# Routed experts carried in the steps of the selective scan, with new slot orders in the head inputs and the column softmax

### What is the reference?

```python
xn = layernorm(x)
# layer 0, first branch: selective scan, 256 channels, 16 states
dA = exp(dt[..., None] * A)
hstate = hstate * dA + (dt * x)[..., None] * B
y = einsum('bdn,bn->bd', hstate, C) + x * D_skip
hidden = xn + (y * silu(z)) @ out_proj
mamba = hidden + (silu(rms(hidden) @ gate) * (rms(hidden) @ up)) @ down
# layer 0, second branch
moe = sum(w[e] * (silu(xn @ wg[e]) * (xn @ wu[e])) @ wd[e] for e in experts) + shared(xn)
x = x + mamba + moe
# layer 3
A = softmax(Q @ K.T, axis=queries)
```

### What was edited?

In layer 0 the routing moves ahead of `mamba`, and `scan_with_experts` takes the place of `selective_scan` and of the routed part of `moe`. It works on 8 segments of 512 tokens; the 16 states are unrolled, and with state n of a segment goes expert pair n of the same tokens, one block. PE adds gate, up, weight and down to its stream. ACT makes the sigmoid of the gate from three activations of the table that the decays use (exp, ln, exp) and copies gate and up out of PSUM. POOL multiplies gate with the sigmoid and then with up. DVE multiplies with the routing weight two blocks later. Each segment's sum of the experts goes over dt, whose columns are no longer needed. The tile x is scratch meanwhile and is loaded again afterwards; `add_in_place` adds the experts and hidden to it. The shared expert becomes a fifth block of the feed-forward with xn as its source.

In `head_inputs` the buffers grow (a from 4 to 6, time from 4 to 5) and the slots of ACT, DVE and POOL get other orders and lags. In `column_softmax_sums` a side projection is made in pieces over three tiles (one, one and two of its four matmuls), ACT copies it out in the last of these, DVE collects one unit later, and the clearing of q and k at the start is cut to the rows that need it and shared with POOL.

```diff
-        y_ps = sc.ps("y_ps", [128, 2, SEG])
-        b_ready, c_ready, b_used = sc.sem("b_ready"), sc.sem("c_ready"), sc.sem("b_used")
...
+        dtx, gate_sb, sig, hid = (scratch[:, 2 * i * CH:2 * (i + 1) * CH].rearrange("p (k c) -> p k c", c=CH) for i in range(4))
+        carry = sc.sb("carry", [128, 2 * D_STATE])
+        c_sb = sc.sb("c_sb", [128, CH])
+        b_ps, c_ps, y_ps = sc.ps("b_ps", [128, CH]), sc.ps("c_ps", [128, CH]), sc.ps("y_ps", [128, 2, CH])
+        g_ps, u_ps, w_ps, o_ps = (sc.ps(n, [128, CH]) for n in ("g_ps", "u_ps", "w_ps", "o_ps"))
...
+                def gate(g, n):
+                    wait(pe, gate_taken, blk(g, n) * 2 + 2)
+                    wait(pe, up_taken, blk(g, n) + 1)
+                    pe.matmul(g_ps[:, :], W["gate"][:, n * 128:(n + 1) * 128], xn[:, now(g)], start=True, stop=True)
+                    pe.matmul(u_ps[:, :], W["up"][:, n * 128:(n + 1) * 128], xn[:, now(g)], start=True, stop=True).then_inc(gate_ready, 1)
+                def factors(g, n):
+                    wait(pe, hid_done, blk(g, n) + 2)
+                    pe.matmul(w_ps[:, :], sel[:, n * 128:(n + 1) * 128], wT[:, now(g)], start=True, stop=True).then_inc(factors_ready, 1)
+                def down(g, n):
+                    wait(pe, hid_done, blk(g, n) + 3)
+                    if n == 0:
+                        wait(pe, out_free, g + 1)
+                    pe.matmul(o_ps[:, :], W["down"][:, n * 128:(n + 1) * 128], hid[:, n % 2, :], start=(n == 0),
+                              stop=(n == NE - 1)).then_inc(down_done, 1)
+                def emit(g):
+                    spread(g, 0)
+                    for n in range(NE):
+                        if known(g, n, 1):
+                            add_up(*at(g, n, 1))
+                        if n + 1 < NE:
+                            spread(g, n + 1)
+                        if known(g, n, 2):
+                            factors(*at(g, n, 2))
+                        gate(g, n)
+                        if known(g, n, 3):
+                            down(*at(g, n, 3))
...
+                def sigmoid(g, n):
+                    wait(act, gate_ready, blk(g, n) + 1)
+                    wait(act, hid_done, blk(g, n) + 1)
+                    act.activation(sig[:, n % 2, :], g_ps[:, :], ACT.Exp, scale=-1.0).then_inc(gate_taken, 1)
+                    act.activation(gate_sb[:, n % 2, :], g_ps[:, :], ACT.Copy).then_inc(gate_taken, 1)
+                    wait(act, up_done, blk(g, n) + 1)
+                    act.activation(up_sb[:, :], u_ps[:, :], ACT.Copy).then_inc(up_taken, 1)
+                    wait(act, gate_taken, blk(g, n) * 2 + 4)
+                    act.activation(sig[:, n % 2, :], sig[:, n % 2, :], ACT.Ln, bias=1.0).then_inc(logged, 1)
+                    wait(act, logged, blk(g, n) + 1)
+                    act.activation(sig[:, n % 2, :], sig[:, n % 2, :], ACT.Exp, scale=-1.0).then_inc(sig_done, 1)
...
+                def silu(g, n):
+                    lasting(sig_done, blk(g, n) + 1)
+                    pool.tensor_tensor(gate_sb[:, n % 2, :], gate_sb[:, n % 2, :], sig[:, n % 2, :], ALU.mult).then_inc(silu_done, 1)
+                    lasting(silu_done, blk(g, n) + 1)
+                    lasting(up_taken, blk(g, n) + 2)
+                    pool.tensor_tensor(gate_sb[:, n % 2, :], gate_sb[:, n % 2, :], up_sb[:, :], ALU.mult).then_inc(up_done, 1)
+                def emit(g):
+                    for n in range(NE):
+                        weigh(g, n)
+                        if known(g, n, 1):
+                            silu(*at(g, n, 1))
...
+                        dve.tensor_tensor(dBx[:, k, :], dtx[:, k, :], b_ps[:, :], ALU.mult).then_inc(b_used, 1)
+                def scan(g, n, k, fresh):
+                    wait(dve, b_used, u(g, n, k) + 2)
+                    wait(dve, decay_ready, u(g, n, k) + 1)
+                    wait(dve, hc_ready, u(g, n, k) + 1)
+                    if not fresh:
+                        wait(dve, carried, u(g, n, k) - 2 * D_STATE + 1)
+                    state = carry[:, n + k * D_STATE:n + k * D_STATE + 1]
+                    dve.tensor_tensor_scan(h[:, k, :], dA[:, k, :], dBx[:, k, :], 0.0 if fresh else state,
+                                           ALU.mult, ALU.add).then_inc(scanned, 1)
+                def keep(g, n, k):
+                    wait(dve, scanned, u(g, n, k) + 3)
+                    dve.tensor_copy(carry[:, n + k * D_STATE:n + k * D_STATE + 1], h[:, k, CH - 1:CH]).then_inc(carried, 1)
+                def times_weight(g, n):
+                    wait(dve, up_done, blk(g, n) + 2)
+                    wait(dve, factors_ready, blk(g, n) + 1)
+                    if known(g, n, 2):
+                        wait(dve, down_done, blk(g, n) - 1)
+                    dve.tensor_tensor(hid[:, n % 2, :], gate_sb[:, n % 2, :], w_ps[:, :], ALU.mult).then_inc(hid_done, 1)
...
+                def take_experts(g):
+                    wait(dve, down_done, g * NE + NE)
+                    dve.tensor_copy(dt[:, 0, now(g)], o_ps[:, :]).then_inc(out_free, 1)
...
+                    for n in range(NE):
+                        inputs(g, n)
+                        scan(g, n, 0, fresh)
+                        scan(g, n, 1, fresh)
+                        keep(g, n, 0)
+                        if known(g, n, 2):
+                            times_weight(*at(g, n, 2))
+                        keep(g, n, 1)
+                        if n == 0 and known(g, n, 1):
+                            take_output(g - 1)
+                        if n == 2 and known(g, n, 3):
+                            take_experts(g - 1)
+                for b in range(B):
+                    emit(b * NSEG, True)
+                    with dve.Fori(b * NSEG + 1, (b + 1) * NSEG) as g:
+                        emit(g, False)
+                times_weight(LAST, NE - 2)
+                times_weight(LAST, NE - 1)
+                take_output(LAST)
+                take_experts(LAST)
...
-        mamba(nc, x, xn, C, io)
-        moe(nc, x, xn, C, ident_b[:, :], io)
+        with Scope(nc, "l0") as sc:
+            wT = sc.sb("wT", [96, T], BF16)
+            route_experts(nc, xn, C, ident_b[:, :], io, wT)
...
-        W = {k: p.view(wt, k) for k in p.at}
-        w, wT = sc.sb("w", [128, NT, NE0]), sc.sb("wT", [96, T], BF16)
-        load(nc, "load_e", [(wt[:, :], io["pack_e"]), (sel[:, :], io["moe_sel"])])
-        route_groups(nc, xn, W["router"], C["tri8"], w[:, :, :])
+        router, w = sc.sb("router", [128, NE0]), sc.sb("w", [128, NT, NE0])
+        at = p.at["router"][0]
+        load(nc, "load_router", [(router[:, :], io["pack_e"][:, at:at + NE0])])
+        route_groups(nc, xn, router[:, :], C["tri8"], w[:, :, :])
         spread_weights(nc, "spread0", w[:, :, :], NE0, wT, ident_b)
-        blk = slice(0, 128)
-        expert_blocks(nc, "experts", xn, [
-            dict(gate=W["gate"][:, j * 128:(j + 1) * 128], up=W["up"][:, j * 128:(j + 1) * 128], func=ACT.Silu,
-                 down=W["down"][:, j * 128:(j + 1) * 128], sel=sel[:, j * 128:(j + 1) * 128]) for j in range(16)] + [
-            dict(gate=W["sgate"], up=W["sup"], func=ACT.Silu, down=W["sdown"])], wT, x, x)
...
             @block.vector
             def _(dve):
...
                 def lows(n):
                     dve.wait_ge(mid, n + 1)
...
                 def lows(n):
                     pool.wait_ge(t_mid, n + 1)
...
-        SIDE_AT = (3, 8, 13)
+        SIDE_AT = {at + n: (kind, ((0,), (1,), (2, 3))[n]) for kind, at in enumerate((3, 7, 11)) for n in range(3)}
...
                     mm.then_inc(summed, 1)
-                def side(seg, e, kind):
-                    if seg.it is not None or e or kind:
-                        pe.wait_ge(side_copied, seg.count(3, 3 * e + kind))
-                    if kind == 0:
-                        pe.wait_ge(side_staged, seg.count(1, e + 1))
+                def side(seg, e, kind, quarters):
+                    if quarters[0] == 0:
+                        if seg.it is not None or e or kind:
+                            pe.wait_ge(side_copied, seg.count(3, 3 * e + kind))
+                        if kind == 0:
+                            pe.wait_ge(side_staged, seg.count(1, e + 1))
                     tile = side_x[:, e % 2, :]
-                    if kind < 2:
-                        for j in range(4):
-                            mm = pe.matmul(side_ps[:, j * 128:(j + 1) * 128], side_weights[kind][:, j * 128:(j + 1) * 128], tile,
-                                           start=True, stop=True)
-                    else:
-                        mm = pe.matmul(side_ps[:, :], tile, side_weights[2], start=True, stop=True)
-                    mm.then_inc(side_made, 1)
+                    for j in quarters:
+                        part = slice(j * 128, (j + 1) * 128)
+                        weight = side_weights[kind][:, part]
```

(65 more changed lines are left out.)

203 lines of the change are left out of this document (97 added, 106 removed).

### What does the profiler show before the change?

One profiled execution on the slowest core, in us unless ns is written; L12 is line 12 of the kernel. 1 busy time (PEld: TensorE's weight loads), 2 busy tenths in 40 slices (PEclk: granted clock), 3 DMA queues, 4 the chain that ended last, 5 costly groups with the idle time before them and its releaser, 6 DMA issues. The chain is left out here.

```text
span 7270.1 us, 82198 instructions
## 1 busy us (share of the span) xinstructions
PE 5207.4 (72%) x23371; PEld 1824.1 (25%) x23371; DVE 5160.6 (71%) x6074; ACT 3896.3 (54%) x5386; POOL 1562.8 (21%) x983
## 2 busy tenths in 40 slices
PE   5466677978854868833333367777775999999999
PEld 2122233433311222200000111111112344444443
DVE  4688845444455666489798489999994688888887
ACT  4333321242444534689799489999993333333333
POOL 0244400000011000000000000000000577777776
PEclk7678788988967988955555689999997999999999
DMA  0000000000003112000000233332331110111110
GB/s 17 4 0 0 0 13 12 0 15 0 0 16 106 34 29 51 17 11 0 13 0 0 73 36 41 38 43 36 44 36 21 44 30 21 24 30 30 30 30 12
DMA packets 204967, 174.58 MB, mean 24 GB/s; under 512 B 145346, under 2 KB 186446, under 8 KB 196526
## 3 DMA queue, kind: packets, MB, share of 16 engines
q1 hardware_dynamic: 204606, 170.09, 12.4%
HBM read 118.80 MB, written 51.23 MB: 23 GB/s over the span
## 5 line engine op out<-in xcount | busy, mean ns | idle before, releaser
L1964 DVE TENSOR_REDUCE cs_neg<-cs_s_ps 128x1 f32<-128x1024 f32 x1024 | 1182.4, 1215 | 112.2 <-PE cs_s_ps L1831 96.1
L1885 ACT ACTIVATE cs_E<-cs_s_ps,cs_neg 128x1024 f32<-128x1024 f32 x1024 | 1134.4, 1120 | 135.9 <-DVE cs_neg L1964 135.9
L2237 ACT ACTIVATE da_P<-da_P 128x1024 f32<-128x1024 f32 x512 | 541.2, 1057 | 930.9 <-DVE da_P L2312 912.1
L2278 POOL TENSOR_TENSOR da_psum<-da_psum,da_P 128x1024 f32<-128x1024 f32 x384 | 904.9, 2357 | 366.7 <-ACT da_P L2237 334.0
L2295 DVE TENSOR_REDUCE da_mx<-da_s_ps 128x1 f32<-128x1024 f32 x512 | 623.9, 1220 | 198.2 <-PE da_s_ps L2161 198.1
L1831 PE MATMUL cs_s_ps<-cs_q,cs_k 64*128 64x512 bf16 x2048 | 390.5, 396 | 372.2 <-ACT cs_E L1885 343.6
L1259 PE MATMUL hypb_o_ps<-hypb_P,hypb_vq 128*32 128x512 f32 (+3 forms) x640 | 193.7, 933 | 607.5 <-DVEq L1649 403.6
L2312 DVE TENSOR_TENSOR da_P<-da_s_ps,da_lift 128x1024 f32<-128x1024 f32 x512 | 600.6, 1215 | 3.5 <-PE da_s_ps L2165 3.4
L2161 PE MATMUL da_s_ps<-da_k,da_q 64*128 64x512 f32 x2048 | 553.1, 618 | 20.8 <-DMA da_v<-vf 15.2
L1842 PE MATMUL cs_r_ps<-cs_E,cs_w 128*32 128x512 f32 x4096 | 551.5, 613 | 1.4 <-POOL cs_w L1924 1.4
L2175 PE MATMUL da_o_ps<-da_P,da_v 128*64 128x512 f32 x2048 | 495.9, 605 | 0.0
(11 more groups left out here) (437 smaller groups left out, 8904.0 us busy)
## 6 DMA issues: line engine op xcount, KB each, us to landing
da_q<-qf SPq DMA_DIRECT2D x32, 512.0 KB, 8.7
da_k<-kf SPq DMA_DIRECT2D x32, 512.0 KB, 10.6
cs_q<-q_parts SPq DMA_DIRECT2D x384, 32.0 KB
cs_k<-k_parts SPq DMA_DIRECT2D x384, 32.0 KB
qf<-cs_side_sb SPq DMA_DIRECT2D x32, 256.0 KB, 3.4
kf<-cs_side_sb SPq DMA_DIRECT2D x32, 256.0 KB, 5.3
vf<-cs_side_sb SPq DMA_DIRECT2D x32, 256.0 KB, 5.8
da_v<-vf SPq DMA_DIRECT2D x16, 512.0 KB, 11.9
```

The source lines that it names most:

```text
L1885: act.activation(E[:, seg.slot(t, E_RING), h, :], s_ps[:, seg.slot(u, RING, 2), :], ACT.Exp, bias=neg[:, g, j, h:h + 1], accum_out=z[:, g, ...
L1964: dve.tensor_reduce(neg[:, g, j, h:h + 1], s_ps[:, seg.slot(u, RING, 2), :], AX.X, ALU.max, negate=True).then_inc(maxed, 1)
L2237: act.activation(P[:, g % RING, :, :], P[:, g % RING, :, :], ACT.Exp).then_inc(exped, 1)
L2278: pool.tensor_tensor(psum[:, :, :], psum[:, :, :], P[:, g % RING, :, :], ALU.add).then_inc(pooled, 1)
```

### How long did it take before?

| | us |
|---|---|
| median of 3 runs (7259.87 to 7271.13) | 7267.65 |
| the profiled execution | 7271.85 |
| its span, first to last instruction | 7270.1 |
| busy: PE / DVE / ACT / POOL | 5207.4 / 5160.6 / 3896.3 / 1562.8 |
| mean granted clock of TensorE | 0.845 |

### What was predicted before the run?

The scan was taken as bound by a path VectorE and GpSimd share, 6.89 us a block. Scan and experts -106, moved work +30, head inputs -31, column softmax -37: -144 on 7271.85, median 4.2 lower, 7124 us (6975 to 7240).

### Did it help?

| us | before | after |
|---|---|---|
| median (4 runs each) | 7263.76 | 7066.67 |
| the profiled execution | 7271.85 | 7057.09 |
| its span | 7270.1 | 7055.3 |

A forecast was written before the change was run, and what follows sets the result against it.

The forecast's parts named there:

- What bounds the scan: Scan with experts: VectorE instructions with both inputs in SBUF and GpSimd's take turns on one path, 6.89 us a block.
- The price of a turn: Scan blocks: a scan costs 1.07 us net, 1.32 whole; a GpSimd product 1.00 net, 1.29 whole; 6.72 a block.
- Rival C: Scan with experts: every turn costs its whole length, 7.80 us a block, stage 1066, total 7240; chance 0.13.
- A: Scan with experts: shared path costs less, engines' own sums bind, 5.5 us a block, total 6946; chance 0.10.
- The new wait of ScalarE: Scan blocks: ScalarE's up copy waits for GpSimd's previous up product; its 3.2 us fit within 4.65, costing nothing.
- The step on TensorE: Scan blocks: next gate and up products wait for ScalarE's up copy, take 1.7 us, wanted only 3.2 us later.
- The ring: Scan blocks: GpSimd's up product, ScalarE's up copy, Ln, Exp, next decays, next scan; forecast with 1.5 us of slack.
- Ends of segments: Scan with experts: 32 us for extra VectorE instructions per segment, 24 for loop-backs, 12 for fill and drain.
- What moves: Outside the scan: shared expert in the feed-forward +21 us, second add +4.5, loads +5; together +30.
- Head inputs: Head inputs: new slots fill waits, a step falls from 9.63 to 7.2 us; -31 us (-10 to -48).
- Column softmax: Column softmax: 2.7 us of waits a head go, ScalarE's copies surface as 1.5; -37 us (-10 to -70).
- Rival B: Scan with experts: TensorE stays at 1.2 GHz, 10.2 us a block, total 7552; chance 0.09.

The follow-up runs named there:

- experiment 5: Changed kernel with the product by up moved from GpSimd to VectorE, which reads up from PSUM, and ScalarE's copy of up gone: 7032.2 us (0.9673).
- experiment 6: Kernel with the product by up on VectorE, with the routing-weight product moved up right behind it, between the two scans: 7003.3 us (0.9642).
- experiment 4: Changed kernel with a second buffer for ScalarE's copy of up: 7025.0 us (0.9675).
- experiments 1 and 2: Changed kernel with one extra unused VectorE product a block: one input from PSUM, 7081.7 us (0.9738); both inputs in SBUF, 7136.1 us (0.9819).
- experiment 7: Kernel with up and weight products on VectorE between the scans, sigmoid product moved there too, reading gate from PSUM, ScalarE's gate copy gone: 6977.9 us (0.9611).

### Why was the prediction right, point by point?

- **What bounds the scan** was right: VectorE's instructions with both inputs in SBUF and GpSimd's products take turns. One more turn costs 1.05 us (GpSimd) or 0.48 (VectorE), one more product out of PSUM nothing. It is not the only bound: one turn less, in experiment 5, brought nothing, because VectorE's order then held the scans up (experiment 6).
- **The price of a turn** was right too. Whole, a scan takes 1.28 and a product 1.28, where 1.32 and 1.29 were forecast. Without the new wait a block takes 6.61, where the turn without waits was put at 6.72. One block of experiment 4 (POOL and DVE's scans) shows it term by term:

```profile
622.16 3.79 DVE L614 TENSOR_TENSOR_SCAN scan_h<-scan_dA,scan_carry,scan_dBx 128x512 f32<-128x512 f32 x2
622.68 2.19 POOL L578 TENSOR_TENSOR x<-x 128x512 f32<-128x512 f32 x1
...
625.14 1.69 POOL L581 TENSOR_TENSOR x<-x,mamba_wt 128x512 f32<-128x512 f32 x1 [0.28 <-ACT mamba_wt L547]
...
626.79 2.50 POOL L574 TENSOR_TENSOR scan_hC<-scan_h,scan_c_sb 128x512 f32<-128x512 f32 x2
...
629.24 2.20 POOL L578 TENSOR_TENSOR x<-x 128x512 f32<-128x512 f32 x1
```

  Behind the end of the sigmoid product (624.87) scan 1 ends 1.08 later (forecast 1.07), the up product 0.88 behind it (1.00), the two C products 2.46 (2.58), and the next scan 0 and sigmoid product together 2.15 (2.07): 6.57. The Trainium skill (SBUF — State Buffer, section Who interferes with whom) says that the shared ports are an exclusive lock and that the instruction issued second fully blocks. By that an estimate is 4 x 1.28 + 2 x 1.28 = 7.68; the run disagrees, about 1 us of start-up a block runs beside the other engine. Rival C is out, and so is A: no version's mean block was near 5.5.
- **The new wait of ScalarE** was wrong. The step that failed is "the next scan 0 finds its decay ready with 1.5 to spare". It rested on the turn scan 0, product by up, scan 1. In the trace the sigmoid product fills the time beside scan 0, and the up product ends behind scan 1. From its end to the next scan 0 only two C products (2.50) are left, not 4.65, and ScalarE's row of work takes just that. The step on TensorE failed with it: it asked when ScalarE wants the next gate and up products, and not what stands behind them, the down product for which VectorE waits 29.8 us. The ring costs 33 us; experiment 4 takes them back. "Holds only its own state copy up" was wrong as well: VectorE's weight product waits about 1 us for GpSimd's up product (1.04 at 630.05), with the next products with B and the scan behind it.
- **That 6.87 met 6.89 is luck.** Without the ring the forecast stands against 6.61 and is 0.28 too high: 0.11 for the turn, and 0.17 for POOL's wait for its own result, which lasts 0.27 but falls beside a scan and costs nothing. The ring, put at nothing, adds 0.26.
- **Ends of segments** were sized too high: 68 us forecast for segments, loop-backs, fill and drain; 914.3 - 128 x 6.87 = 35 measured, 3.7 at each of 7 boundaries and 9 for fill and drain. That, and a stage of 1047 rather than 1056 before (windows cut wider than the first and last instruction), makes -133 out of -106.
- **What moves** was right: +27.3 for +30. The feed-forward with its fifth block takes 110.8 for 87.0 (+24, forecast +21), the second add 4.42. From issue to first product the three loads take 2.2 (router), 15.0 (selector and experts) and 10.8 us (with x), where the experts', the selector's and the feed-forward's took 12.4, 5.8 and 5.0: +4.8 for the +5 forecast. The remaining -6 is spread over changes of under 2 us between the stages.
- **Head inputs** were right: 6.9 us a step for the 7.2 forecast. POOL's products still stretch one or two VectorE instructions a step:

```profile
2024.03 1.52 DVE L1193 TENSOR_TENSOR hi_a<-hi_a,hi_f 128x512 f32<-128x512 f32 x1
...
2026.08 0.68 DVE L1176 TENSOR_TENSOR hi_turned<-hi_t_ps,l2p_sin 128x512 f32<-128x512 f32 x1
...
2033.08 0.68 DVE L1176 TENSOR_TENSOR hi_turned<-hi_t_ps,l2p_sin 128x512 f32<-128x512 f32 x1
```

- **Column softmax**: the mechanism was right, the forecast of 1.2 us a head too low (and 1.2 x 32 is 38, not 37). Away from the loop-backs a head takes 38.64 for 40.55. The term that failed is the 1.5 us by which ScalarE's three copies were to come to the surface, of the 2.7 of VectorE's waits; only 0.8 are left: VectorE's idle time in the stage (its length less VectorE's busy 1210) fell from 118 to 66 us, the whole gain, and two waits that were 0.74 are 0.22 and 0.29:

```profile
4366.39 2.36 DVE L2077 TENSOR_REDUCE cs_neg<-cs_s_ps 128x1 f32<-128x1024 f32 x2 [0.22 <-PE cs_s_ps L1941]
...
4395.36 4.62 DVE L2077 TENSOR_REDUCE cs_neg<-cs_s_ps 128x1 f32<-128x1024 f32 x4 [0.29 <-PE cs_s_ps L1941]
```

- **Causal attention**, forecast as untouched, is 20 us shorter in the pair of profiles. Its dot and cosine heads take 790 to 815 us over thirteen profiles: 815, 800 and 795 with the old head inputs, 795 in the changed kernel, and 805 with the new head inputs on the old kernel. So the head inputs are not the cause, and which cause it has stays open. The medians' difference, 197, has little of it: the other stages add up to 194.5.
- **Rival B** did not come: the granted clock rose from 0.79 to 0.93.
- **Not seen**: that a stage behind the change could move by 51 us because its code lies elsewhere. It did not happen here; with one part of the change alone it took nearly half of that part's gain (51 of 114, 41 of 85).

### What carries over to other kernels?

Work that shares engines pays by the turn on a shared path, so count the turns, and have a product read one input from PSUM where it can: moving two products from GpSimd to VectorE that way, in an order that suits it and without ScalarE's two copies, brought 89 us on top of the 197. An instruction that must wait its turn holds up its engine's whole queue, so instructions that don't use the path belong between those that do. And before a change is judged by one part alone, look at the stages that it doesn't touch: here one of them moved by 51 us with the place of its code.

### What did the runs show of the hardware that was not expected?

- A loop of the last attention costs 51 us more or less with the place of its code in TensorE's instruction stream, at the same instructions (1607.5 and 1658.4 us), with five blocks of instructions more fetched in the slow case; moving the code by 24 fp32 products in one kernel and by 40 in the other carries the two cases into each other. An edit to VectorE's stream alone moved the same stage by 15 us (1622.2 and 1622.8 in experiments 1 and 2). Where those come from is open: the second instruction queue moved 44 packets there instead of 39, but so it did in experiment 7, where the stage took 1607.2.
- TensorE's granted clock in the scan rose to 0.93 when the experts' products filled its idle time, and to 0.98 with the second buffer for up (both between 400 and 1100 us of the span).
